# Moving the values of the last attention behind the norm of the third layer's experts, with a ring of four buffers, and issuing the first tile's expert weights between the scatters

## The diff under test

The plan of the four parts goes from (9, 6, 8, 5) to (1, 7, 14, 6) pairs. The buffers of the values are four, and lie in the second of the two `w1` slots; so the load of tile 1's `w1` waits until every store of parts 0 to 2 has landed. In all three expert layers, the load of tile 0's `w1` is issued by GpSimd after the scatters of the first four token tiles, and the wait for the scatters' landing ahead of the `w1` loads is gone (SyncE still waits for them before it loads tiles from `xs`).

```diff
+    RING = 4
...
-    def lay_out(self, kn, sb, slots, plan):
-
-        self.slots, self.vb = slots, sb("f_vb", [P, 2, 2, D])
+    def lay_out(self, slots, room, plan):
+
+        self.slots, self.vb = slots, room.rearrange("p (r a d) -> p r a d", r=self.RING, d=D)
...
+    def stored(self, r, upto):
+
+        return len(range(r, upto - 1, self.RING))
...
-            kept = kn.sema(f"f_out{q % 2}", DMA)
-            if q >= 2:
-                act.wait_ge(kept.sem, kept.at(q // 2))
-            to = f.vb[0:h, q % 2, 0:n, :]
+            r = q % f.RING
+            kept = kn.sema(f"f_out{r}", DMA)
+            if q >= f.RING:
+                act.wait_ge(kept.sem, kept.at(q // f.RING))
+            to = f.vb[0:h, r, 0:n, :]
...
+def fold_stored(kn, f, part, eng):
+
+    for r in range(f.RING):
+        kept = kn.sema(f"f_out{r}", DMA)
+        eng.wait_ge(kept.sem, kept.at(f.stored(r, f.ended(part))))
...
-            fold.lay_out(kn, sb, [s[:, 512 * i:512 * i + 512] for s in a.h_slot for i in range(2)], (9, 6, 8, 5))
+            fold.lay_out([s[:, 512 * i:512 * i + 512] for s in a.h_slot for i in range(2)],
+                         a.w1[:, 1, :, :].rearrange("p c f -> p (c f)"), (1, 7, 14, 6))
...
+    def weights(m):
+        e = expert_of(pool, a, m)
+        if m >= 2 or a.gated:
+            pool.wait_ge(h_full.sem, h_full.at(a.first + max(m - 1, 0)))
+        if a.f and m == 1:
+
+            fold_stored(kn, a.f, 2, pool)
+        pool.dma_start(a.w1[:, m % 2, :, :],
+                       w["w1"][bass.ds(e, 1), :, :].rearrange("a (c p) f -> p (a c) f", p=P)).then_inc(wl[m % 2].sem, DMA)
+        expert_dma(a, f"wl{m % 2}")
+
     for n in range(NT):
+        if n == 4:
+
+            pool.wait_ge(routed.sem, routed.at(1))
+            weights(0)
         for k in range(a.K):
             pool.indirect_dma_start(
                 out=kn.dram["xs"], out_offset=bass.IndirectOffsetOnAxis(ap=a.to_u[:, k * NT + n:k * NT + n + 1], axis=0),
                 in_=a.xn[:, n, :], in_offset=None).then_inc(scatter.sem, DMA)
-    pool.wait_ge(scatter.sem, scatter.at(a.K * NT))
-    pool.wait_ge(routed.sem, routed.at(1))
-    for m in range(a.M):
-        e = expert_of(pool, a, m)
-        if m >= 2 or a.gated:
-            pool.wait_ge(h_full.sem, h_full.at(a.first + max(m - 1, 0)))
-        pool.dma_start(a.w1[:, m % 2, :, :],
-                       w["w1"][bass.ds(e, 1), :, :].rearrange("a (c p) f -> p (a c) f", p=P)).then_inc(wl[m % 2].sem, DMA)
-        expert_dma(a, f"wl{m % 2}")
+    for m in range(1, a.M):
+        weights(m)
```

More of the change, by code:

```diff
@@ L1511, in fold_close @@
         kn.sema(f"f_ctx{k}", DMA).close(2)
-        kn.sema(f"f_out{k}", DMA).close(B * f.PAIRS // 2)
-        ends.append(f"f_out{k}")
+    for r in range(f.RING):
+        kn.sema(f"f_out{r}", DMA).close(f.stored(r, 1 + B * f.PAIRS))
+        ends.append(f"f_out{r}")
     return [(kn.sema(n).sem, kn.sema(n).base) for n in ends]
```

## The program it belongs to

```python
x = x + jnp.tanh(g_ffn[1]) * _L1_ffn_ref(_layernorm(x, axis=-1), ...)    # top 1 of 8 experts, relu
...
x = x + jnp.tanh(g_ffn[2]) * _L2_ffn_ref(_layernorm(x, axis=-1), ...)    # top 1 of 8, capacity N/8, gelu
x = x + jnp.tanh(g_xattn[3]) * _L3_xattn_ref(_layernorm(x, axis=-1), ctx_1024, ctx_1024, ...)
x = x + jnp.tanh(g_ffn[3]) * _L3_ffn_ref(_layernorm(x, axis=-1), ...)    # top 2 of 8, a gate network, selu

def _L3_xattn_ref(q, k, v, Wq, bq, Wk, bk, Wv, bv, Wo, bo):
    query, key_p, value = q @ Wq + bq, k @ Wk + bk, v @ Wv + bv
    scores = jnp.einsum('bqd,bkd->bqk', query / jnp.sqrt(jnp.float32(D)), key_p)
    return jnp.einsum('bqk,bkd->bqd', jax.nn.softmax(scores, axis=-1), value) @ Wo + bo
```

## Where the time went without the edit

| | |
|---|---|
| median of 3 runs | 4095.14 us |
| the profiled execution, its own time | 4096.31 us |
| its span in the profile | 4095.1 us |
| mean granted clock of TensorE | 0.932 |
| TensorE matmul busy | 3522.0 us (86%) |
| VectorE busy | 2211.1 us (54%) |
| ScalarE busy | 2057.1 us (50%) |
| GpSimd busy | 609.5 us (15%) |
| the expert layer of layer 2: its first load is issued | at 3035.14 us |
| its first scatter and its first tile's up matmuls start | at 3113.29 and 3141.61 us |

### One profiled run, no edit

The page is one execution under the profiler, slowest core; times in us unless marked ns, Lnnn a source line. Parts: engine busy times, 40 slices in busy tenths (PEclk is TensorE's granted clock), DMA queues, the critical chain, the costliest instruction groups (busy, mean ns, idle before and its releaser), DMA issues.

```text
span 4095.1 us, 53445 instructions
## 1 busy us (share of the span) xinstructions
PE 3522.0 (86%) x19306; PEld 1897.0 (46%) x19306; DVE 2211.1 (54%) x3483; ACT 2057.1 (50%) x4506; POOL 609.5 (15%) x621
## 2 busy tenths in 40 slices
PE   5999999988589999998798699999977979884993
PEld 2334343335323333334696133333336856674992
DVE  6766666737477677772304677777721133451332
ACT  2566666652236666665333266767642322342661
POOL 2111121001143522001202101010001100003003
PEclk8999999998879999998899699999987989997996
DMA  8132323025554422204664612122035420304555
GB/s 184 48 82 64 83 68 85 7 79 178 161 156 87 115 63 64 49 1 121 211 232 146 178 47 74 33 65 49 1 125 194 153 73 33 115 1 143 184 184 94
DMA packets 262303, 412.69 MB, mean 101 GB/s; under 512 B 46251, under 2 KB 191091, under 8 KB 259867
## 3 DMA queue, kind: packets, MB, share of 16 engines
q1 hardware_dynamic: 220422, 283.60, 25.2%
q0 software_dynamic: 27360, 98.58, 7.8%
q10 hardware_dynamic: 14261, 27.10, 2.0%
HBM read 287.52 MB, written 127.07 MB: 101 GB/s over the span
## 4 chain that ended last, share of the span: by engine, by line
PE 67%; DVE 16%; DMA 6%; issue 3%; POOL 3%; ACT 3%; SPq 1%; ACTq 0%; POOLq 0%; DVEq 0%
PE pv L1255 14%; PE m L1219 11%; DVE mxp L1106 11%; PE s L1241 9%; PE h L2345 8%; PE y L2354 8%; PE m L1276 2%; PE y L1684 2%; PE s L1193 2%; PE s L1664 2%; PE m L1268 1%; DMA xn<-ys,slot_u 1%; POOL xs L2137 1%; PE s L1203 1%; PE m L1262 1%
## 5 line engine op out<-in xcount | busy, mean ns | idle before, releaser
L1106 DVE TENSOR_REDUCE mxp<-m 128x1 f32<-128x802 f32 x1536 | 1445.3, 986 | 476.9 <-PE m L1219 474.6
L1342 ACT ACTIVATE e_t<-s 128x512 f32<-128x512 f32 (+1 forms) x2496 | 1356.9, 599 | 682.1 <-PE s L1241 681.1
L1219 PE MATMUL m<-kaug,qaug 97*128 97x401 bf16 x3072 | 808.9, 346 | 110.6 <-DMA qaug<-qready 46.4
L1241 PE MATMUL s<-qaug,kaug 100*128 100x512 bf16 (+1 forms) x2496 | 861.9, 384 | 14.7 <-ACT e_t L1342 11.8
L1255 PE MATMUL pv<-e_t,v 128*32 128x512 f32 (+1 forms) x4992 | 669.1, 608 | 0.2
L1241 PEld LDWEIGHTS s<-qaug,kaug 100*128 100x128 bf16 (+1 forms) x2496 | 235.3, 100 | 684.5 <-ACT e_t L1342 484.4
L1219 PEld LDWEIGHTS m<-kaug,qaug 97*128 97x128 bf16 x3072 | 274.1, 99 | 511.1 <-DVE mxp L1106 223.6
L2354 PE MATMUL y<-w,hT 128*128 (+1 forms) x1504 | 344.9, 383 | 11.6 <-DVE hT L2190 11.6
L2354 PEld LDWEIGHTS y<-w,hT 128*128 128x128 f32 x1504 | 282.1, 193 | 48.1 <-issue 6.4
L2345 PE MATMUL h<-xtT,w 128*128 128x128 f32 x2496 | 297.6, 279 | 7.3 <-issue 3.5
L2345 PEld LDWEIGHTS h<-xtT,w 128*128 128x128 f32 x2496 | 291.1, 195 | 8.4 <-issue 7.7
(11 more groups left out here) (305 smaller groups left out, 3352.4 us busy)
## 6 DMA issues: line engine op xcount, KB each, us to landing
w<-in_L_w POOLq DMA_DIRECT2D x78, 1024.0 KB, 5.3
w<-in_L_w SPq DMA_DIRECT2D x24, 1024.0 KB, 13.3
kaug<-kparts SPq DMA_DIRECT2D x16, 1200.8 KB
kaug<-kready SPq DMA_DIRECT2D x32, 600.4 KB
kaug<-kready SPq DMA_DIRECT2D x16, 1200.8 KB
kready<-p_ks SPq DMA_DIRECT2D x36, 384.0 KB, 4.5
p_ctx<-in_ctxT SPq DMA_DIRECT2D x24, 512.0 KB, 5.7
values<-p_vb ACTq DMA_DIRECT2D x24, 512.0 KB, 4.9
```

The costliest lines, as they stand in the source:

```text
L1106: dve.tensor_reduce(a.mxp[:, u.g % 2, half, n:n + 1], a.m_slot[u.m % 2][:].rearrange("p (a n) -> p a n", a=2)[:, :, 0:PIECE + 1], AX.XY, A ...
L1219: m = pe.matmul(slot[:, 512 * k:512 * k + PIECE + 1], a.qaug[0:R_MAX, u.g, j, P * qc:P * qc + P], a.kaug[0:R_MAX, u.g, j, k0:k0 + PIECE + ...
L1241: pe.matmul(slot[0:KW[u.k], :], a.kaug[0:R_ALL, u.g, u.j, P * u.k:P * u.k + KW[u.k]], a.qaug[0:R_ALL, u.g, u.j, :], start=True, stop=True) ...
L1342: act.activation(a.e_t[0:KW[u.k], e % 2, u.j, :], a.s_slot[u.s % 3][0:KW[u.k], :], ACT.Exp).then_inc(s_free.sem, 1)
```

## On the chip

The edit hardly moved the run time (-0.42%).

The changed kernel takes 4076.46 us (median of 13 runs, 4071.41 to 4086.01), the kernel before 4094.51 us beside it on the same chip (13 runs). The ratio is 0.9958, 95% interval 0.9949 to 0.9966: 17 us faster, between 14 and 21. In the profiled executions the span goes from 4095.1 to 4075.3 us, at the same mean clock (0.932 and 0.933).

A forecast was written before the change was run, and what follows sets the result against it. Layer 2's experts were taken as bound, up to the tile loop, by one serial chain from pairs through norm and routing to loads. Sum: 24 + 2 + 1.5 - 2.5 = 25 us off, giving 4070 us, 4061 to 4081 in 8 of 10 cases.

The forecast's parts named there:

- the norm follows the first pair, and the scatters move up 24 us: Layer 2's experts: norm ends 26 us earlier, part 1's extra pair costs 2.1 us; rank, routing and scatters move up 24.
- early weights gain about 2 us in layer 2 and 1.5 us in layer 3: Tile 0's weights among the scatters: 5.45 us wait gone, about 2 us added to GpSimd; 1.5 us back in layer 3.
- 2 to 3 us given back, since w2, contexts and stores crowd the stretch from 3080 us: Layer 2: 14.2 MB from near 3080 last to 3117 us; tile 1 starts near 3125; 2 to 3 us off.
- An extra pair behind the loop hides under the gather: Layer 2, part 3 of the plan: its extra pair was to cost no time, hidden under the gather.
- The way to a slower kernel, half the DMA rate in the crowd: Layer 2: 14.2 MB at half rate last until near 3155, loop 8 us later, 4103 us; chance of slower 0.02.

The follow-up runs named there:

- thirteen pairs: The changed kernel with plan (1, 7, 13, 7) in place of (1, 7, 14, 6), no load moved: 4074.95 us, ratio 0.9957.

## Looking back

### Why the prediction was right on the whole, and where its sum was off

The forecast was 4070 us, 4061 to 4081, with 25 us gained; measured were 4076.46 us and 17 us.

**The main cause.** In layer 2's experts the second tile of the loop starts 96.3 us after the layer's first load instead of 112.4, and from there on both kernels take the same 143.9 us to the next norm. These 16.1 us are the gain. They come from the norm, the routing and the scatters no longer waiting for copies that waited for stores in a saturated DMA: in the kernel before such waits were 17.0 us ahead of the norm, with nine pairs and four buffers 7.2, and in the changed kernel none. There are two ways out of these waits, and either is enough: with four buffers and the old plan the kernel gained 0.32% and tile 1 started at 97.0 us; with the new plan and two buffers it gained 0.38% and tile 1 started at 95.8; with neither, and of the change only the early weights and the place of the buffers kept, it gained nothing (ratio 1.0002) and tile 1 started at 110.9.

**Step: the norm follows the first pair, and the scatters move up 24 us.** Right in size: counted from the layer's first load, the first scatter moved from 78.2 to 53.7 us, 24.5 us. Two misses cancel in it, which is luck: the gate logits came 27.9 us sooner and not 26, and from them to the first scatter it took 3.4 us longer and not 2.1. The step gave all of it to the plan, and that was wrong: it had named the copies' waits for stores and had no term for the four buffers. Putting the nine pairs back ahead of the norm, with the four buffers kept, cost only 8.7 of the 24.5 us.

**Step: early weights gain about 2 us in layer 2 and 1.5 us in layer 3.** Wrong. The load costs GpSimd 0.9 us between the scatters (16 scatters start within 19.98 instead of 19.06 us), half of what was forecast. In layer 2 tile 0's transposes stand behind the last pair and its late context, so the early weights lie ready and idle. In layer 3 the wait for them is gone, but tile 1's weights, now issued before the scatters have landed, are in flight together with the first xs tiles, which take 4.2 instead of 2.06 us: 0.5 us is left (that the one slows the other is read from the trace; no run moved this load alone). In layer 1 the same stretch became 1.1 us longer. All three layers together, the early weights measured as nothing with the old plan and two buffers (ratio 1.0002, 0.9993 to 1.0012). What they bring in the changed kernel was not measured by a run of its own. The Trainium skill ("DMA: Bandwidth & Descriptors", section "Issuing engines are not separate DMA queues") says that transfers started by different engines run on the same 16 DMA engines and interleave; by that, a load on GpSimd's queue shares them with one on SyncE's, and the 4.2 against 2.06 us in layer 3 agree.

**Step: 2 to 3 us given back, since w2, contexts and stores crowd the stretch from 3080 us.** The mechanism was right and the time of the crowd too: estimated until 3117 us, and the last context's pair started at 3117.33, with DMA at 403 GB/s until then. Mis-sized was what follows it. From there to tile 1's up matmuls the forecast took 8 us and it was 13.2: the pair alone took 3.75 us after 15.5 us of idle time, at a granted clock of 0.50 in the idle stretch, that is the level of 1.2 GHz; then the copy, the store until 3124.5, and the weights until 3130.5. From the first scatter to tile 1 the changed kernel needs 42.7 us, the kernel before 34.3: 8.4 us were given back, and the sum had 2.5, against which it set 2 us from the early weights.

**What gives them back.** SyncE's queue issues in order, and four w2 loads stand behind a context that may only be loaded when batch 2's pairs are done. The plan moved those pairs from 3060 to 3079 us, so the queue stood still for 21 us with DMA at a share of 0.43, and then everything came at once. With batch 0's context moved behind all w2 loads, and no byte more or less, the same stretch took 30.8 instead of 42.7 us and the kernel 4066.14 us (ratio 0.9938). With the old plan the same move brought 1.4 us of tile 1's start. Taking only the one pair that needs the late context out of the way brought 3.1 us of the stretch and nothing that could be measured in the time. So the plan is worth about 10 us (ratio 0.9938 against 0.9962 with the old plan, both with the loads reordered, on two chips, the intervals just touching), and in the change as it was made most of that was hidden by the order of the loads: with four buffers and the old order of loads the kernel had 0.9958 with the new plan and 0.9968 without it, intervals that overlap.

**Parts that came out as forecast.** An extra pair behind the loop hides under the gather: 143.89 against 143.86 us (a seventh pair there cost 1.2 us). The way to a slower kernel, half the DMA rate in the crowd, did not happen: it ran at 403 to 405 GB/s.

What is left of the profile's 19.8 us beyond layer 2's 16.1: 1.0 us was there before layer 2 began, and the last matmuls of layer 3's gate network took 5.17 instead of 6.65 us. That these 1.5 us are the clock's and not the change's was not tested. The 16.1 us fit the time's 17 us better than the profile's 19.8: the profiled execution of the kernel before took 4096.31 us, 1.8 above its median.

### What to carry to other kernels

Work that was moved out of the way moves its loads as well: when a load waits in an in-order queue for that work, all loads behind it move too, so look for a stretch in which DMA falls idle just before one in which it is full, and let loads that wait for nothing go first. When one change has two parts that both relieve the same wait, undo each alone before crediting either. A prefetch is worth the wait that it ends only if nothing else ends later at the same place, and it takes its bandwidth from whoever loads beside it.

### What the runs showed of the hardware

A load can take long to issue when others were just issued on the same queue: four 1 MB loads of SyncE took 14.89 us, eight took 27.71, and one context of 1.6 MB behind four of them took 11.55 us, while a context of the same size took 0.37 us when the queue had issued nothing for 21 us. An xs tile of 128 KB took 2.06 us to land where DMA was nearly idle when it was issued (layer 3 before, a share of 0.12 from 3729.86 to 3731.10 us), 4.2 beside one load of 1 MB, and 7.0 in the full stretch of layer 2 with thirteen pairs. TensorE's granted clock was 0.50 in the idle stretch from 3108 to 3117 us and 1.00 from 3079 to 3094, when it had been busy since 3054; from 3059 to 3079, busy all the time too, it was 0.67. The pair behind the idle stretch took 3.75 us; the 52 matmuls of part 1 took 14.47 us, or 2.2 us for eight, and the 96 of part 2 from 3080.92 on took 20.89 us, or 1.7 us for eight.
